# Deformable sum of a four-stage convolution block: sixteen 32x32 tiles for the products, slots built in pairs

## The chip, the cores and the metric

The kernel runs on one core of a Trainium2 chip. The metric is the device time of one execution in microseconds (us), the median of the runs. The core's engines are PE (TensorE: matmuls; its weight loads are shown as PEld), DVE (VectorE), ACT (ScalarE), POOL (GpSimd) and SP (SyncE, which issues DMAs).

## The reference

The input x has 16 images of 64 channels and 16x16 pixels. Four blocks follow each other, each added to x after a group norm over pairs of channels: a focal modulation block (L0), a deformable convolution (L1), a graph-like block (L2: a softmax over similarities of 4096 nodes) and a convolution with binary weights and inputs (L3). The change lies in L1:

```python
value = xf @ vp_w.T + vp_b                       # 8 groups of 8 channels
om = depthwise3x3(x) @ om_w.T + om_b             # per group: 9 taps x (offset y, offset x, mask)
py = y + base_y + off_y;  px = x + base_x + off_x
y0, x0 = floor(py), floor(px);  ty, tx = py - y0, px - x0
# bilinear gather of value at (y0, x0), (y0, x0+1), (y0+1, x0), (y0+1, x0+1); zero outside the image
out = einsum('nhwgk,nhwgkc->nhwgc', mask, sampled)
x = x + out @ op_w.T
```

## The kernel before, in words

**Layout.** In the deformable part a partition is an image column (x, 16 of them) of a group (8), and the free dimension holds the 16 rows times 16 images, 256 numbers, of one channel or one map.

**The sum over windows.** Offsets are small, so a tap reaches only a window of 5x5 neighbours. The bilinear weight of a neighbour is a product of a hat in y, a hat in x and the mask. ACT makes the hats out of the maps (`row_y` and `hats_x`, lines 747 to 818; maps are turned by DVE at L1115), POOL multiplies the hats in y with the masks (`mask_hats`, L587) and then with the hats in x (`fold_rows`, L597; three instructions per fold, each 128x768). There are nine folds (`FOLDS`), of which DVE makes the first (L1125). They lie in five buffers (`folds`); one of them covers `sizes_y`, which ACT's check of the offsets still reads (L814, semaphore "over"), so POOL waits for that check before fold 3 (L619).

A **slot** s is one of the 25 neighbours (by, bx), taken row by row in the order `ROWS` = 0, 4, 1, 3, 2. Its weights are the sum of 1 to 9 terms, the same slices of folds moved along x by a matmul with a shift matrix (`add_term`, L1497: 64x64 tiles of PE's array, 256 columns). Taps 1, 3, 5 and 7 are stored with the halves of the partitions swapped, which takes tiles off the diagonal. Each slot has two halves, i = 0 and 1, by the rows of the array that add to it. `build_slots(t)` (L1502) adds the first half of slot t + 1 and the second of slot t, after a wait on "slot_half" for PE's own earlier half, since both write one bank. Four banks of PSUM (4 to 7) hold the slots.

**The products.** For every slot DVE multiplies the values by the slot's weights, in two instructions of 128x1024 (L1145, hh = 0 and 1: four channels each), which read the values in `vpad`, padded by two rows of zeros above and below, at `by` rows, and write one of five buffers (`ring`). PE then adds each product to the sum in banks 0 to 3, moved along x by a shift matrix or the identity (`accumulate`, L1476 to L1487: 2x2 tiles of 64x64 with 512 columns; the off-diagonal tiles bring the two halves to their places). Every float32 matmul shows in the trace as two instructions, each with a weight load.

**The order on PE** (L1537 to L1548): builds -1, 0, 1; a warm-up of six small matmuls; then for every slot p: `accumulate(p, 0)`, `build_slots(p + 2)`, `accumulate(p, 1)`. DVE waits for "slot_ready" of p (L1137) and for room in the ring (L1144); from p = 12 and at 21 it reduces the offset check and makes a flag that would start a slow path for large offsets (L1136, L1140; PE's part is L1545). After the last product DVE turns the sum (L1155) and PE applies op_w (k2, L1559), whose weights SP brings in eight DMAs (`raw2`, L453).

## Time and profile before

| what | us |
|---|---|
| three timings | 318.33, 318.22, 316.47 |
| median | 318.22 |
| the profiled execution | 316.38 |
| its span, first to last instruction | 314.6 |
| PE, DVE, ACT, POOL busy in it | 283.5, 269.0, 168.3, 119.2 |

The span is what the profile's times count from; some 1.8 us lie around it. Shares of busy time are averages over stages with different limits. The deformable sum lies between 120 and 188 us.

### The profile page before, as it was taken

The page shows a single profiled execution, that of the slowest core. Times are in us where ns is not written, and L with a number is a line of the kernel's source. Part 1 is how long each engine was busy: PE and PEld are TensorE (multiplying, and loading weights), DVE is VectorE, ACT ScalarE, POOL GpSimd, SP SyncE. Part 2 cuts the span into 40 slices and gives each one's busy share as a digit, 9 for nine tenths or more (in the row PEclk, how much of TensorE's full clock was granted, in tenths as well). Part 3 has the DMA queues.
Part 4 walks back from the last instruction along what each step waited for, and adds up shares of the span by engine and source line. Part 5 has one row for each costly group of instructions (what it writes and reads, how often), then busy time and mean ns, then how long its engine had stood idle before and what let it go on. Part 6 is the DMA issues. An engine that isn't in the chain of part 4 may idle for free.

```text
span 314.6 us, 6089 instructions
## 1 busy us (share of the span) xinstructions
PE 283.5 (90%) x2294; PEld 172.7 (55%) x2294; DVE 269.0 (85%) x404; ACT 168.3 (53%) x302; POOL 119.2 (38%) x163
## 2 busy tenths in 40 slices
PE   7788999589699999999999999569999999998995
PEld 7435997337354444567886644464433344357662
DVE  6789999798977599999988666984999999999763
ACT  1399563024250999940000003597889888999221
POOL 4003999983710669989997007000000000000000
PEclk9999999989999999999999999979999999999999
DMA  3421000000000000000000000353000000000003
GB/s 117 124 95 47 32 5 0 2 1 0 2 1 0 0 0 2 0 2 2 3 0 2 2 1 2 134 135 135 0 0 0 0 0 0 0 2 0 2 3 133
DMA packets 6462, 7.78 MB, mean 25 GB/s; under 512 B 2084, under 2 KB 4644, under 8 KB 6436
## 3 DMA queue, kind: packets, MB, share of 16 engines
q1 hardware_dynamic: 5684, 6.78, 6.9%
q10 hardware_dynamic: 752, 0.65, 0.7%
q8 instruction: 17, 0.28, 0.4%
q14 instruction: 9, 0.07, 0.1%
HBM read 4.28 MB, written 2.10 MB: 20 GB/s over the span
## 4 chain that ended last, share of the span: by engine, by line
PE 65%; DVE 13%; issue 10%; ACT 8%; ACTq 3%; DVEq 0%
PE ps L1483 15%; PE ps L1346 14%; PE ps L1360 9%; PE ps L1601 8%; PE ps L1497 6%; PE ps L1381 4%; ACT arena L886 3%; PE ps L1684 3%; ACT arena L869 2%; ACTq L393 2%; PE ps L1581 2%; ACT arena L667 1%; DVE arena L1261 1%; DVE arena L1244 1%; PE ps L1661 1%
## 5 line engine op out<-in xcount | busy, mean ns | idle before, releaser
L1601 PE MATMUL ps<-arena 128*128 (+1 forms) x256 | 63.3, 380 | 6.4 <-ACT arena L869 5.0
L869 ACT ACTIVATE arena<-ps 128x2048 f32<-128x2048 f32 x32 | 60.1, 1879 | 8.0 <-PE ps L1601 8.0
L1601 PEld LDWEIGHTS ps<-arena 128*128 (+1 forms) x256 | 24.3, 97 | 40.7 <-issue 14.1
L597 POOL TENSOR_TENSOR arena<-arena 128x768 f32<-128x768 f32 x21 | 40.2, 1950 | 4.8 <-ACT arena L772 4.6
L1244 DVE TENSOR_TENSOR arena<-arena 128x1024 f32 (+3 forms) x34 | 36.6, 1153 | 4.0 <-ACT arena L869 4.0
L1145 DVE TENSOR_TENSOR turns<-arena,ps 128x1024 f32<-128x1024 f32 x30 | 35.2, 1216 | 1.5 <-PE ps L1497 1.5
L1346 PE MATMUL ps<-turns,k 128*128 128x512 f32 x80 | 34.8, 593 | 0.1
L1483 PE MATMUL ps<-turns,shift 64*64 64x512 f32 x200 | 33.5, 592 | 0.0
L1360 PE MATMUL ps<-arena 64*64 64x240 f32 (+3 forms) x576 | 29.7, 361 | 4.2 <-issue 2.6
L1261 DVE TENSOR_TENSOR arena<-arena 128x1024 f32<-128x1024 f32 (+13 forms) x30 | 32.2, 1153 | 0.3
L1497 PE MATMUL ps<-arena,shift 64*64 64x256 f32 x192 | 30.6, 379 | 0.1
L831 ACT ACTIVATE xs<-ps 128x512 f32<-128x512 f32 x2 | 1.2, 596 | 55.1 <-DVE stats L1169 55.1
L1360 PEld LDWEIGHTS ps<-arena 64*64 64x64 f32 x576 | 24.9, 133 | 9.7 <-issue 5.4
L1381 PE MATMUL ps<-ident 128*128 128x128 f32 x186 | 25.1, 298 | 1.6 <-POOL ident L492 1.6
L1145 DVE TENSOR_TENSOR arena<-arena,ps 128x1024 f32<-128x1024 f32 x20 | 23.7, 1216 | 2.8 <-PE ps L1497 2.8
L1346 PEld LDWEIGHTS ps<-turns,k 128*128 128x128 f32 x80 | 15.1, 190 | 19.6 <-issue 18.7
L1381 PEld LDWEIGHTS ps<-ident 128*128 128x128 f32 x186 | 24.3, 212 | 2.9 <-POOL ident L492 1.6
L1483 PE MATMUL ps<-arena,shift 64*64 64x512 f32 x120 | 23.3, 595 | 0.0
L587 POOL TENSOR_TENSOR arena<-arena 128x768 f32<-128x768 f32 x9 | 16.3, 1830 | 17.4 <-ACT arena L778 17.4
L1115 DVE STREAM_TRANSPOSE arena<-ps 128x512 f32<-128x512 f32 x16 | 15.8, 1068 | 6.3 <-PE ps L1346 6.3
L1497 PEld LDWEIGHTS ps<-arena,shift 64*64 64x64 f32 x192 | 16.0, 133 | 8.8 <-issue 5.9
L1483 PEld LDWEIGHTS ps<-turns,shift 64*64 64x64 f32 x200 | 13.9, 133 | 5.1 <-issue 2.7
(239 smaller groups left out, 515.0 us busy)
## 6 DMA issues: line engine op xcount, KB each, us to landing
scratch_x<-xs SPq DMA_DIRECT2D x4, 256.0 KB
arena<-arena SPq DMA_DIRECT2D x2, 512.0 KB, 3.3
out<-arena SPq DMA_DIRECT2D x4, 256.0 KB, 2.1
xs<-in_x SPq DMA_DIRECT2D x8, 64.0 KB
xs<-in_x ACTq DMA_DIRECT2D x8, 64.0 KB
arena<-in_toep SPq DMA_DIRECT2D x1, 448.0 KB, 5.5
arena<-in_toep SPq DMA_DIRECT2D x1, 320.0 KB, 3.0
raw<-in_pw SPq DMA_DIRECT2D x8, 40.0 KB
```

The costliest lines, as they stand in the source:

```text
L587: pool.tensor_tensor(out=v, in0=v, in1=maps_of(MASK, dy), op=ALU.mult).then_inc(sem("masked"), 1)
L597: pool.tensor_tensor(out=view(folds[i % len(folds)], dx * 3 * PX, [(PX, 3), (1, PX)]), in0=view(hy, (by - dy) * W + (dy * 3 + dx) * PX, [( ...
L869: act.activation(E[k], ps[:, (k % 2) * 2048:(k % 2 + 1) * 2048], ACT.Exp, scale=0.5 / SPLIT ** 2, accum_out=rowsum[:, bass.ds(i, 1)]).then ...
L1145: dve.tensor_tensor(out=view(ring[m % RING], 0, [(512, 2), (PX, 2), (1, PX)]), in0=view(vpad, 2 * hh * 320 + by * HW, [(4 * 320, 2), (320, ...
L1244: dve.tensor_tensor(out=cc, in0=cc, in1=E[k][:, lo * P:hi * P], op=ALU.add).then_inc(sem(name), 1)
L1261: dve.tensor_tensor(out=cc, in0=cc, in1=E[k][:, lo * P:(lo + n) * P], op=ALU.add).then_inc(sem(name), 1)
L1346: ins = pe.matmul(dst, w[:, (c2 * nset + s) * P:(c2 * nset + s + 1) * P], view(src, h * 1024 + c2 * PX, [(512, 2), (1, PX)]), start=(c2 == ...
L1360: ins = pe.matmul(view(bank(b0 + i), y0 * HW, [(1, (y1 - y0) * HW)], 64 * j, 64), view(wt, (slot * k + dy + r) * 64, [(1, 64)], 64 * i, 64 ...
L1381: ins = pe.matmul(bank(b, P), ident, ident, start=True, stop=True)
L1483: ins = pe.matmul(view(bank(2 * i + hh), 0, [(1, 512)], 64 * j, 64), view(w, 64 * i, [(1, 64)], 64 * i, 64), view(ring[(2 * p + hh) % RING ...
L1497: return pe.matmul(slot(s, 64 * j, 64), view(w, 64 * i, [(1, 64)], 64 * i, 64), view(folds[f % len(folds)], col * PX, [(1, PX)], 64 * i, 6 ...
L1601: ins = pe.matmul(bank(b0 + q), w, m[:, bass.ds(i * P + 512 * q, 512)], start=(t == 0), stop=(t == 1 and q > 0))
```

## The change

The values are no longer padded (`values_x`), and products and product matmuls cover only columns of rows inside the image (`inside`): 224 of 256 for by = 0 and 4, 240 for 1 and 3. Two memsets on DVE clear what the first products leave out. `accumulate` uses 32x32 tiles, 4x4 of them, with up to 256 columns; this puts the channels in another order (`chunk_of`), which the DMAs of `raw2`, now sixteen, follow. Slots are built in groups (`GROUPS`, mostly pairs) in two stages, in the first of which the first slot gets its half 0 and the second its half 1; a group is built after the calls of the group two before it. The warm-up before the products goes. On ACT the first offset check (L814) moves behind the hats in x of the middle row; POOL waits for it before folds 4 and 5 instead of fold 3, as fold 4 has the buffer now, and makes fold 6 before the last masks. Left out below: the same renaming in the slow path, which does not run here.

```diff
@@ -139,7 +139,7 @@
         omX = cut(0, 32 * PX)
-        vpad = cut(8192, 2560)
+        values_x = cut(8192, FULL)
         hx = cut(20992, 3 * TAPS * PX)
@@ -148,16 +148,22 @@
         ring = [turns[:, 2304 + c * 1024:3328 + c * 1024] for c in range(3)] + [cut(19968, 1024), cut(6912, 1024)]
-        RING, SLOTS, ROW, LEAD = len(ring), 25, 5, 2
+        RING, SLOTS, ROW = len(ring), 25, 5
+        GROUPS = [(s, s + 1) for s in range(0, 20, 2)] + [(20,), (21,), (22, 23), (24,)]
         A = sb("A", 3 * PX)
...
         FOLDS = [(by, dy) for by in ROWS for dy in range(3) if 0 <= by - dy < 3]
-        folds = [cut(10752 + c * 2304, 2304) for c in range(4)] + [turns[:, 0:2304]]
+        folds = [cut(10752 + c * 2304, 2304) for c in range(3)] + [turns[:, 0:2304], cut(17664, 2304)]
...
-            return (None, 3 + dx, 6 + dx, 10 + 2 * dx, 17 + 3 * dx)[row] + 1
+            return (None, 3 + dx, 6 + dx, 10 + 2 * dx, 19 + 2 * dx)[row] + 1
+
+        def inside(by):
+
+            y0 = max(0, 2 - by) * HW
+            return y0, PX - abs(by - 2) * HW, (by - 2) * HW
         SWAPPED = (1, 3, 5, 7)
@@ -204,6 +210,10 @@
             return view(ps, (4 + s % 4) * 512, [(1, PX)], p0, n)
+
+        def chunk_of(i, j):
+
+            return 4 * ((i ^ j) // 2) + (i ^ j) % 2
...
...
@@ -446,12 +456,11 @@
                                  ).then_inc(sem("map_bias_in"), 16)
-            for half in range(2):
-                for c4 in range(2):
-                    for sh in range(2):
-                        row = (c4 + 2 * sh) * 8 + 4 * (sh ^ half)
-                        sp.dma_start(raw2[64 * half + 32 * c4 + 16 * sh:64 * half + 32 * c4 + 16 * sh + 16, :],
-                                     dram(pw2, row * 128, [(128, 4), (0, 4), (1, 128)])).then_inc(sem("raw2_in"), 16)
+            for j in range(4):
+                for i in range(4):
+                    p, row = 32 * j + 8 * i, 8 * i + chunk_of(i, j)
+                    sp.dma_start(raw2[p:p + 8, :], dram(pw2, row * 128, [(2 * 128, 2), (0, 4), (1, 128)])
+                                 ).then_inc(sem("raw2_in"), 16)
@@ -538,7 +547,7 @@
             last.then_inc(sem("k1_maps"), 1)
-            pool.wait_ge(sem("raw2_in"), 128)
+            pool.wait_ge(sem("raw2_in"), 256)
             pool.tensor_tensor(out=view(k2, 0, [(4, 128), (1, 4)]), in0=view(raw2, 0, [(1, 128), (0, 4)]),
@@ -567,9 +576,6 @@
-
-            pool.wait_ge(sem("x1_ready"), 8)
-            pool.memset(view(vpad, 0, [(320, 8), (288, 2), (1, 2 * HW)]), 0.0).then_inc(sem("vpad_zero"), 1)
@@ -616,17 +622,18 @@
             mask_hats(0, 1)
-            pool.wait_ge(sem("over"), 1)
             pool.wait_ge(sem("hats_x"), 3)
...
             pool.wait_ge(sem("masked"), 8)
+            pool.wait_ge(sem("over"), 1)
             fold_rows(4, 5)
+            fold_rows(6)
             mask_hats(1, 1)
             pool.wait_ge(sem("masked"), 9)
-            fold_rows(6, 7, 8)
+            fold_rows(7, 8)
             pool.wait_ge(sem("window_done"), 1)
@@ -811,11 +818,11 @@
             row_y(1, below, above)
-            act.activation(beyond[:, 0:W], sizes_y, ACT.Relu, bias=minus_one[:, :],
-                           accum_out=over[:, 0:1]).then_inc(sem("over"), 1)
             act.wait_ge(sem("maps_turned"), 16)
...
             rest_of_x(1)
+            act.activation(beyond[:, 0:W], sizes_y, ACT.Relu, bias=minus_one[:, :],
+                           accum_out=over[:, 0:1]).then_inc(sem("over"), 1)
             act.wait_ge(sem("hats_x"), 3)
@@ -1097,9 +1104,8 @@
                 dve.wait_ge(sem("value_bias"), 2 + 2 * (nq // 2))
-                dve.transpose(cols(vpad, 2 * HW, 20 * HW, nq), to_rows_in(omN[1], nq)).then_inc(sem("v0_ready"), 1)
-
-            dve.wait_ge(sem("vpad_zero"), 1)
+                dve.transpose(cols(values_x, 0, PX, nq), to_rows_in(omN[1], nq)).then_inc(sem("v0_ready"), 1)
+
             turn_values(0)
@@ -1118,6 +1124,8 @@
             turn_maps(1, 0)
+            for hh in range(2):
+                dve.memset(view(ring[hh], 0, [(PX, 4), (1, 2 * HW)]), 0.0).then_inc(sem("ring_zero"), 1)
             turn_maps(1, 1)
@@ -1138,13 +1146,16 @@
                     dve.tensor_scalar(flag[0:1, :], bank(5)[0:1, PX:PX + 1], 0.0, None, ALU.is_gt).then_inc(sem("flag"), 1)
+                y0, n, dy = inside(by)
                 for hh in range(2):
                     m = 2 * p + hh
+                    if m == RING - 1:
+                        dve.wait_ge(sem("maps_turned"), 16)
                     if m >= RING:
                         dve.wait_ge(sem("window_added"), m - RING + 1)
-                    dve.tensor_tensor(out=view(ring[m % RING], 0, [(512, 2), (PX, 2), (1, PX)]),
-                                      in0=view(vpad, 2 * hh * 320 + by * HW, [(4 * 320, 2), (320, 2), (1, PX)]),
-                                      in1=view(slot(p), 0, [(0, 2), (0, 2), (1, PX)]), op=ALU.mult).then_inc(sem("window_prod"), 1)
+                    dve.tensor_tensor(out=view(ring[m % RING], y0, [(512, 2), (PX, 2), (1, n)]),
+                                      in0=view(values_x, 2 * hh * PX + y0 + dy, [(4 * PX, 2), (PX, 2), (1, n)]),
+                                      in1=view(slot(p), y0, [(0, 2), (0, 2), (1, n)]), op=ALU.mult).then_inc(sem("window_prod"), 1)
             dve.wait_ge(sem("flag"), 1)
@@ -1478,15 +1489,16 @@
                 w = ident if bx == 2 else shift[bx]
-                for i in range(2):
-                    for j in range(2):
-                        ins = pe.matmul(view(bank(2 * i + hh), 0, [(1, 512)], 64 * j, 64),
-                                        view(w, 64 * i, [(1, 64)], 64 * i, 64),
-                                        view(ring[(2 * p + hh) % RING], 512 * (i ^ j), [(1, 512)], 64 * i, 64),
-                                        start=(p == 0), stop=(p == SLOTS - 1))
+                y0, n, _ = inside(ROWS[p // ROW]) if p else (0, PX, 0)
+                for j in range(4):
+                    for i in range(4):
+                        ins = pe.matmul(view(bank(i), hh * PX + y0, [(1, n)], 32 * j, 32),
+                                        view(w, 32 * i, [(1, 32)], 32 * i, 32),
+                                        view(ring[(2 * p + hh) % RING], PX * (i ^ j) + y0, [(1, n)], 32 * i, 32),
+                                        start=(p == 0 and hh == 0), stop=(p == SLOTS - 1 and hh == 1))
                 ins.then_inc(sem("window_added"), 1)
-            def add_term(s, i, swapped, n):
+            def add_term(s, i, swapped, n, begins):
@@ -1496,30 +1508,30 @@
                                  view(folds[f % len(folds)], col * PX, [(1, PX)], 64 * i, 64),
-                                 start=(n == 0 and (i == 0 or other == 0)),
-                                 stop=(n == mine - 1 and (i == 1 or other == 0)))
-
-            def build_slots(t):
-
-                if t + 1 == 0:
-                    pe.wait_ge(sem("fold_first"), 1)
-                elif t + 1 < SLOTS and t + 1 >= ROW and (t + 1) % ROW < 3:
-                    row, dx = divmod(t + 1, ROW)
-                    pe.wait_ge(sem("folded"), folded_of(row, dx))
-                upper = [terms(t + 1, sw) if t + 1 < SLOTS else [] for sw in (False, True)]
-                lower = [terms(t, sw) if t >= 0 else [] for sw in (False, True)]
-                last = {}
-                if t >= 0:
-                    pe.wait_ge(sem("slot_half"), t + 1)
-                for n in range(max(len(l) for l in upper + lower)):
-                    for s, i, l, sw in ((t + 1, 0, upper, False), (t + 1, 0, upper, True), (t, 1, lower, True),
-                                        (t, 1, lower, False)):
-                        if n < len(l[sw]):
-                            last[i] = add_term(s, i, sw, n)
-                if t + 1 < SLOTS:
-                    last[0].then_inc(sem("slot_half"), 1)
-                if t >= 0:
-                    last[1].then_inc(sem("slot_ready"), 1)
+                                 start=(n == 0 and (begins or other == 0)),
+                                 stop=(n == mine - 1 and (not begins or other == 0)))
+
+            def add_halves(group, stage):
+
+                for n in range(TAPS):
+                    for s, i in zip(group, (stage, 1 - stage)):
+                        for sw in (i == 1, i == 0):
+                            if n < len(terms(s, sw)):
+                                ins = add_term(s, i, sw, n, stage == 0)
+                return ins
+
+            def build_slots(k):
+
+                group = GROUPS[k]
+                for s in group:
+                    row, dx = divmod(s, ROW)
+                    if s == 0:
+                        pe.wait_ge(sem("fold_first"), 1)
+                    elif row and dx < 3:
+                        pe.wait_ge(sem("folded"), folded_of(row, dx))
+                add_halves(group, 0).then_inc(sem("slot_half"), 1)
+                pe.wait_ge(sem("slot_half"), k + 1)
+                add_halves(group, 1).then_inc(sem("slot_ready"), len(group))
@@ -1534,18 +1546,19 @@
             pe.wait_ge(sem("maps_turned"), 12)
-            for t in range(-1, LEAD):
-                build_slots(t)
+            build_slots(0)
+            build_slots(1)
             pe.wait_ge(sem("maps_turned"), 16)
-            warm_up(6, 0)
-            for p in range(SLOTS):
-                accumulate(p, 0)
-                if p + LEAD == 20:
+            pe.wait_ge(sem("ring_zero"), 2)
+            for k, group in enumerate(GROUPS):
+                for p in group:
+                    accumulate(p, 0)
+                    accumulate(p, 1)
+                if 17 in group:
                     pe.wait_ge(sem("over_rows"), 1)
                     pe.matmul(bank(5)[0:1, PX:PX + 1], oversum, ones[:, 0:1], start=True, stop=True).then_inc(sem("over_all"), 1)
-                if p + LEAD < SLOTS:
-                    build_slots(p + LEAD)
-                accumulate(p, 1)
+                if k + 2 < len(GROUPS):
+                    build_slots(k + 2)
             pe.wait_ge(sem("flag"), 1)
...
             with pe.If(far == 1):
```

## Rows read from the trace of the kernel before

**Rows 1.** The page, chain that ended last: by engine, by line.
```profile
PE 65%; DVE 13%; issue 10%; ACT 8%; ACTq 3%; DVEq 0%
PE ps L1483 15%; PE ps L1346 14%; PE ps L1360 9%; PE ps L1601 8%; PE ps L1497 6%; PE ps L1381 4%; ACT arena L886 3%; PE ps L1684 3%; ACT arena L869 2%; ACTq L393 2%; PE ps L1581 2%; ACT arena L667 1%; DVE arena L1261 1%; DVE arena L1244 1%; PE ps L1661 1%
```

**Rows 2.** By stretches: length, busy of PE, PEld, DVE, ACT, POOL; PEclk, DMA share, GB/s.
```profile
150.00:160.00 10.00, 10.00 (x125) 8.14 (x121) 9.80 (x9) 0.00 (x0) 9.92 (x6) 1.00 0.01 2
160.00:170.00 10.00, 10.00 (x125) 7.19 (x120) 8.72 (x9) 0.00 (x0) 10.00 (x7) 1.00 0.01 2
170.00:180.00 10.00, 10.00 (x130) 6.70 (x124) 6.97 (x7) 0.00 (x0) 1.11 (x1) 1.00 0.01 2
180.00:188.00 8.00, 8.00 (x68) 3.66 (x61) 4.71 (x5) 0.00 (x0) 0.00 (x0) 1.00 0.00 0
62.00:66.00 4.00, 3.68 (x6) 1.46 (x6) 3.90 (x7) 1.90 (x3) 3.41 (x7) 0.57 0.00 0
205.00:209.00 4.00, 2.90 (x29) 2.93 (x30) 3.45 (x6) 4.00 (x7) 0.00 (x0) 0.57 0.56 144
```

**Rows 3.** Timelines of PE and its loads: start, us, what, count, idle before.
```profile
120.58 0.19 PEld L1497 LDWEIGHTS ps<-arena,shift 64*64 64x64 f32 x2 [0.76 <-issue]
121.28 0.20 PEld L1497 LDWEIGHTS ps<-arena,shift 64*64 64x64 f32 x6 [0.51 <-PE ps L1497]
...
124.54 0.21 PEld L1483 LDWEIGHTS ps<-turns,shift 64*64 64x64 f32 x8
...
168.60 0.19 PE L1545 MATMUL ps<-ones,sm 128*1 128x1 f32 x2
...
185.24 2.25 PE L1483 MATMUL ps<-arena,shift 64*64 64x512 f32 x13
...
294.13 3.69 PE L1661 MATMUL ps<-arena,ident 128*32 128x256 f32 x64 [0.48 <-DVE arena L1281]
...
296.96 0.86 PE L1661 MATMUL ps<-arena,ident 128*32 128x256 f32 x12
297.75 0.82 PE L1381 MATMUL ps<-ident 128*128 128x128 f32 x5
```

**Rows 4.** Timeline of DVE.
```profile
106.96 2.03 DVE L1115 STREAM_TRANSPOSE arena<-ps 128x512 f32<-128x512 f32 x2 [1.45 <-PE ps L1346]
...
122.55 3.47 DVE L1145 TENSOR_TENSOR turns<-arena,ps 128x1024 f32<-128x1024 f32 x3
...
188.14 2.51 DVE L1155 STREAM_TRANSPOSE turns<-ps 128x512 f32<-128x512 f32 x4 [2.55 <-PE ps L1483]
```

**Rows 5.** Groups by form: count, busy us, mean ns, idle before.
```profile
L1145 DVE TENSOR_TENSOR turns<-arena,ps 128x1024 f32<-128x1024 f32 x30 | 35.2, 1216 | 1.5 <-PE ps L1497 1.5
...
L1145 DVE TENSOR_TENSOR arena<-arena,ps 128x1024 f32<-128x1024 f32 x20 | 23.7, 1216 | 2.8 <-PE ps L1497 2.8
...
L1244 DVE TENSOR_TENSOR arena<-arena 128x1024 f32 x16 | 19.5, 1221 | 4.0 <-ACT arena L869 4.0
...
L1244 DVE TENSOR_TENSOR arena<-arena 128x896 f32 x16 | 17.4, 1086 | 0.0
```

**Rows 6.** One line, L1497: ns min/median/max, first and last start, forms.
```profile
L1497 PE MATMUL ps<-arena,shift x192: 376/376/427, 120.6 to 182.8; 64*64 64x256 f32 x192
```

**Rows 7.** Timeline of POOL.
```profile
59.93 1.04 POOL L542 TENSOR_TENSOR k<-raw,fold 128x512 f32<-128x512 f32 x1
...
135.14 5.39 POOL L597 TENSOR_TENSOR arena<-arena 128x768 f32<-128x768 f32 x3 [2.21 <-ACT arena L772]
...
155.01 16.10 POOL L597 TENSOR_TENSOR arena<-arena 128x768 f32<-128x768 f32 x9
```

**Rows 8.** Timeline of ACT.
```profile
128.29 2.20 ACT L814 ACTIVATE small<-arena,minus_one 128x2304 bf16<-128x2304 f32 x1
130.40 0.19 ACT L814 ACTIVATION_READ_ACCUMULATOR small<-arena,minus_one 128x1 f32 x1
```

**Rows 9.** Timeline of SP's queue.
```profile
29.45 5.43 SPq L453 DMA_DIRECT2D raw<-in_pw  x8
```

12 lines of the change are left out of this document (6 added, 6 removed).

## Prediction, made before the changed kernel ran

> **What bounds the kernel now.** I read the page first, for the lines that carry the chain, then the table by stretches for the stage that the change touches, then the timelines of the four engines there. The reader is to see this. The chain lies on PE for 65% of the span, and two of its lines are the change's own, L1483 (products added) and L1497 (slots built): 15% and 6% of 314.6 us [rows 1]. They run from 120.58 us to 185.24 + 2.25 = 187.49 us, 66.9 us [rows 3]; in the stretches from 150 on PE is busy all the time at a granted clock of 1.00 [rows 2]. DVE is busy until 160, then for 8.72 and 6.97 us of ten and 4.71 of eight [rows 2]. So DVE carries the first 35 us, and PE the last 30, where slots have more terms; the two totals lie close together.
>
> PE's own sum shows it full. A 256-column float32 matmul is two instructions; in the 32-column tiles of L1661, 64 of them take 3.69 us, which is (3.69 - 0.38)/63 = 53 ns each, four at a time, so a round of four takes 4 x 53, about 0.21 us; I use 0.216 [rows 3]. A product call now is 2 x 2 matmuls of 512 columns in four 64x64 tiles: two passes of 0.43, 0.86 us. The slots' halves, taken per build as twice the largest of the four tiles' lists, make 112 rounds. 50 x 0.86 + 112 x 0.216 = 67.2 us, against 66.9 measured. DVE's: products follow each other every (3.47 - 1.216)/2 = 1.13 us [rows 4, 5], 50 of them 56.5 us, with 1.5 + 2.8 us of waits for slots [rows 5].
>
> **The change, part by part.**
> *Products on DVE.* Rows by = 0 and 4 keep 224 of 256 columns, 1 and 3 keep 240, 2 all. An instruction of 1024 elements costs 1221 ns and one of 896 costs 1086 (L1244) [rows 5], 1.05 ns an element, so products come every 0.995, 1.06 and 1.13 us: 20 x 0.995 + 20 x 1.06 + 10 x 1.13 = 52.4 us, 4.1 less.
> *Product calls on PE.* Each becomes 16 matmuls of 32x32 tiles with n columns, 32 instructions with their weight loads. If all sixteen tiles run at once, a call is two passes of n/256 x 0.216: 0.38 to 0.43, 0.40 on average, so 20 us in place of 43. The trace shows no sixteen tiles. What it shows: four column tiles that each read their own stream run at full rate (53 ns, above), and in a fresh burst eight weight loads of different tiles, with four matmuls among them, start within 0.21 - 0.13 = 0.08 us, 11 ns apart at most [rows 3]; 32 such in a call are 0.35 us, under 0.40. Bounds: 0.40 by that rate, and 0.83 from the two one-column matmuls at 168.60, both to one tile, which take 164 ns each and 0.19 us together, so start 26 ns apart (x 32) [rows 3]. No row has columns pass faster, so none less than 0.38. I take 0.40, since the calls go round different tiles and the nearest rows are L1661's and the burst.
> *Slots.* The same 324 matmul instructions, now in 14 groups of one or two slots, each in two stages with a wait on PE's own semaphore between. The largest list of a tile, doubled, for both stages gives 4, 8, 4, 8, 4, 8, 12, 4, 12, 8 rounds for the ten pairs and 8, 12, 20, 8 for (20), (21), (22,23), (24): 120 rounds, 25.9 us. Each own wait costs what the first builds show: two rounds from 120.58, next load 121.28, 0.70 - 0.43 = 0.27 us, of which the old order later hid nearly all under products [rows 3]. 14 x 0.27 = 3.8 us.
> *Changes of tile shape.* Products are now 32x32 and slots 64x64, so PE changes shape 27 times; before, only at L1545. The row at 297.75 (L1381 after L1661) prices one: the last 32-column matmul starts at 296.96 + 0.86 - 0.38 = 297.44, the next in another shape 0.31 later, 0.09 more than a round; the first load is uncovered for another 0.05 (a first matmul of L1497 takes 427, the others 376 ns) [rows 3, 6]. 0.14 each, 3.9 us. From both sides: 0 (hidden under a wait for DVE) and 0.5 each. The Trainium skill ("TensorEngine Tiling (Array Packing)", Key Properties) says that changing the tiling mode drains the engine; the row agrees, with 0.09 us.
> *PE's total:* 20 + 25.9 + 3.8 + 3.9 = 53.6 us, beside DVE's 52.4. They take turns, though: products of a group wait for its slots, and group k + 2 is built only after group k's calls.
> *Offset check on ACT.* L814 (2.20 + 0.19 us, at 128.29) goes behind the x hats, so the last of L772 ends 2.2 us earlier, and POOL's row 3, which waited 2.21 us for it until 135.14, starts at 132.94 [rows 7, 8]. POOL then has no idle time in either order: its end at 171.11 becomes 168.9, and the pairs of folds that slots 20, 21 and 22 need come at 161.8, 165.3 and 168.9 (1.79 each, from 155.01, 9 in 16.10) [rows 7]. fold_rows(4, 5) now waits for the check, which ends near 135.2, before POOL gets there (140.1).
> *At nothing:* 16 issues for raw2 instead of 8 (eight more in 5.4 us on SP, to about 40 us; POOL wants them at 59.9) [rows 7, 9]; two memsets of 128 elements, put where DVE waits 1.4 us per pair of transposes [rows 4]; the padding memset and its wait; the six warm-ups, which stood while the first products were made; DVE's wait at its fifth product for its own transposes, ended before. If the cover of the memsets were gone they would cost some 0.3 us.
>
> **The hand-over, step by step.** First product at 122.55 as now. Slots 0 to 9: 20 x 0.995 to 142.45; slots 10 to 19: 20 x 1.06 to 163.7. Each group must be ready before: build = 0.14 + rounds x 0.216 + 0.27, and 0.22 until DVE sees it. The tightest is (16, 17): the calls of 12 and 13 end at 151.5, ready at 154.7, wanted at 155.2. No wait until here.
> Slot 20: folds at 161.8 and 0.06, + 0.14 + 1.73 + 0.27 + 0.22 = 164.2; products to 166.4. Slot 21: PE has four calls of (18, 19) after that build, 1.6 us, from 164.0 to 165.7; + 3.2 = 168.9; products to 171.2. Slots 22, 23: two calls to 169.7, + 0.14 + 4.32 + 0.27 + 0.22 = 174.7; products to 179.2. Slot 24 ready at 177.8; products to 181.5. Last call and its end: + 0.7 = 182.2 us, against 187.50. Gain 5.3 us: of the 23 us that PE is spared, most only turns PE's work into waits for DVE, and 6.5 us of DVE waits at slots 20 to 22 stay. What follows starts at 182.8 rather than 188.14 and moves rigidly.
> The profiled execution took 316.38 (span 314.6): 311.1. The three timings are 318.33, 318.22, 316.47. Two stretches at a mean clock of 0.57 over 4 us (62 to 66, 205 to 209) are (1 - 0.57) x 4/0.5 = 3.4 us at the lower, half level (1.2 GHz) each [rows 2], worth up to 1.7 us: about the distance between the timings. I add half of 1.84 us for the median: **312.0 us**.
>
> **The rivals.**
> A. *Sixteen tiles start one after another* (slower). If a matmul can start only some 26 ns after the last one, as at 168.60 [rows 3], a call is 0.83 us and PE's total 75.2 us. PE then never waits: 120.6 + 75.2 + 0.4 = 196.2, 8.7 us later than now, 325 us. It decides where 120.6 + 33.6 + 50 calls reach 187.5: from about 0.65 us a call, 20 ns an instruction; at 0.75 it costs some 5 us. For it: no long run here has matmuls starting more often than the 53 ns of L1661 [rows 3], and now 32 must start in 0.40 us, and an instruction stream this dense is shown nowhere. Against: those streams were bound by columns, and the burst at 124.54. The Trainium skill states both: a floor of about 25 ns start to start ("TensorE: Matmul & The Clock Gate", Wait — 56ns, not 53.3ns?) and about 4 ns per tile when tiles are packed (same page, Part 3). By the first this rival holds, by the second the forecast; no row here settles it for sixteen.
> B. *Changes of shape and own waits cost more*: at 0.5 us each PE needs 41 x 0.5 = 20.5 us for them, 120.6 + 20 + 25.9 + 20.5 = 187.0, and with a wait for folds 187.9: no change, about 317 us for this execution, 318 for the median. For it: two such things per group, where PE is late from slot 20 on. Against: the rows say 0.14 and 0.27.
> C. *Tiles overlap only partly*: at 0.6 us a call PE's 63.6 us end at 184.2, and with some 1.4 us of waits for folds and products at 185.6: gain 1.9, 315.4 us.
> D. *The check's move brings nothing*: POOL as late as now, 2.2 us, and all from slot 20 on with it: gain 3.1 us, 314.2 us.
>
> **How the numbers follow.** A measurement of this kernel tells about 1% from no change. Forecast 0.68; D 0.06; C 0.07; B 0.04; A 0.15. Faster by over 1% (under 315.0): 0.73, from the forecast and most of D; same (315.0 to 321.4): 0.12, from B, C and the rest; slower 0.15, A. The forecast's own range is 309 to 315; down, a missing stretch of low clock (1.7) and hidden shape changes (1.5). The range for 8 in 10 is 308.5 to 320, leaving out full A.
>
> **What would show it.** Calls of 32 matmuls taking 0.40 us; products at 995 to 1130 ns pitch; POOL's last fold at about 169; DVE waits of some 2.5 us before slot 21 and 3.5 before 22; the last product call ending near 182. Wrong if DVE waits for room in the ring (for L1483's successor) rather than for slots, or if the matmuls start 20 ns or more apart.

## The result, and the profile after

The change gains a third of a per cent: 317.01 us median (20 runs, 314.90 to 318.49) against 318.11 us (20 runs, 316.33 to 318.88), a ratio of 0.9963, 95% interval 0.9945 to 0.9981. The forecast was 312.0 us, a gain of 6.2 us; the medians show 1.1. The profiled execution after has a span of 315.8 us against 314.6, longer, though the median is shorter; what is longer lies outside the stage, as told below.

The page of the kernel after, its chain that ended last, by engine and by line:

```profile
PE 55%; ACT 13%; DVE 12%; issue 11%; POOL 5%; ACTq 3%; DVEq 0%; POOLq 0%
PE ps L1371 9%; PE ps L1357 9%; PE ps L1509 8%; PE ps L1495 8%; PE ps L1614 8%; PE ps L1392 4%; POOL arena L603 3%; ACT arena L893 3%; PE ps L1697 3%; ACT arena L876 2%; PE ps L1440 2%; POOL arena L593 2%; ACTq L403 2%; ACT arena L674 1%; DVE arena L1272 1%
```

L1495 is now the products' line (before L1483), L1509 the slots' (before L1497), L1156 the products on DVE, L603 the folds, L1166 the transposes that end the stage. The products fell from 15% of the span to 8%, but the slots rose from 6% to 8% [rows 1]. Inside the stage the chain is still PE's. Here is that chain, in order of time, from the fold that the third group of slots waits for on; the columns are start, length, what:

```profile
127.06 1.83 POOL arena L603
128.94 0.67 PE ps L1509 x4
...
156.03 1.48 PE ps L1509 x20
157.55 1.53 PE ps L1509 x20
159.08 2.58 PE ps L1495 x119
...
180.49 1.10 issue
```

From 128.94 to 180.43 there is nothing in it but PE's two lines, two one-column matmuls and gaps of 0.04 to 0.07 us; behind that it goes over DVE's last products. The forecast had PE wait for DVE here until slot 20, at about 162. The stretches say the same (columns as in [rows 2], and the first two answer to stretches there):

```profile
150.00:160.00 10.00, 9.85 (x355) 6.08 (x344) 9.05 (x9) 0.00 (x0) 9.92 (x7) 1.00 0.02 4
...
170.00:180.00 10.00, 9.88 (x211) 5.74 (x200) 3.45 (x4) 0.00 (x0) 0.32 (x1) 1.00 0.02 5
...
60.00:70.00 10.00, 7.85 (x17) 3.13 (x17) 9.55 (x21) 2.19 (x4) 8.20 (x20) 0.66 0.01 2
```

DVE's timeline shows where it has to wait for slots (in brackets, idle before and who ended it), which answers to [rows 4]:

```profile
123.90 3.05 DVE L1156 TENSOR_TENSOR turns<-arena,ps 128x896 f32<-128x896 f32 x3
...
144.09 3.28 DVE L1156 TENSOR_TENSOR turns<-arena,ps 128x960 f32<-128x960 f32 x3 [0.18 <-PE ps L1509]
...
149.58 1.15 DVE L1156 TENSOR_TENSOR arena<-arena,ps 128x960 f32<-128x960 f32 x1 [1.08 <-PE ps L1509]
...
159.13 1.15 DVE L1156 TENSOR_TENSOR turns<-arena,ps 128x960 f32<-128x960 f32 x1 [0.94 <-PE ps L1509]
...
174.31 0.14 DVE L1148 TENSOR_SCALAR flag<-ps 1x1 int32<-1x1 f32 x1 [3.26 <-PE ps L1509]
...
180.45 1.22 DVE L1156 TENSOR_TENSOR arena<-arena,ps 128x1024 f32<-128x1024 f32 x1 [3.74 <-PE ps L1509]
181.59 3.48 DVE L1156 TENSOR_TENSOR turns<-arena,ps 128x1024 f32<-128x1024 f32 x3
...
188.90 0.72 DVE L1166 STREAM_TRANSPOSE turns<-ps 128x512 f32<-128x512 f32 x1 [1.56 <-PE ps L1495]
```

The stage, from the first product to the first of the ending transposes, took 188.90 - 123.90 = 65.00 us, against 188.14 - 122.55 = 65.59 before [rows 4] and a forecast of 182.8 - 122.55 = 60.3. It began 1.35 us later. Ahead of it lie more stretches at TensorE's lower clock: the row for 60 to 70 above has a mean clock of 0.66, that is (1 - 0.66) x 10/0.5 = 6.8 us at 1.2 GHz, where the execution before had 3.4 us [rows 2]; two more such stretches of 3.4 us lie at 13 and 85. They change from one execution to the next: three of the kernels below run the same instructions ahead of the stage as this one and began it at 122.2, 122.8 and 125.2 us. So I compare the stage's length, which this leaves out, as well as the medians.

Last, PE's weight loads, where the cause shows (start, length, count, idle before):

```profile
159.01 0.98 PEld L1495 LDWEIGHTS ps<-arena,shift 32*32 32x32 f32 x64 [0.39 <-issue]
159.90 1.30 PEld L1495 LDWEIGHTS ps<-turns,shift 32*32 32x32 f32 x64
161.59 0.63 PEld L1509 LDWEIGHTS ps<-arena,shift 64*64 64x64 f32 x12 [0.39 <-issue]
...
163.75 0.23 PEld L1495 LDWEIGHTS ps<-turns,shift 32*32 32x32 f32 x32 [0.39 <-DVE turns L1156]
163.97 0.76 PEld L1495 LDWEIGHTS ps<-arena,shift 32*32 32x32 f32 x32
164.64 0.70 PEld L1495 LDWEIGHTS ps<-arena,ident 32*32 32x32 f32 x32
165.25 0.69 PEld L1495 LDWEIGHTS ps<-turns,ident 32*32 32x32 f32 x32
...
166.44 0.20 PEld L1509 LDWEIGHTS ps<-arena,shift 64*64 64x64 f32 x4
...
171.16 0.63 PEld L1509 LDWEIGHTS ps<-arena,shift 64*64 64x64 f32 x8 [0.39 <-issue]
...
174.19 1.01 PEld L1495 LDWEIGHTS ps<-turns,shift 32*32 32x32 f32 x64 [0.39 <-issue]
175.61 0.14 PEld L1509 LDWEIGHTS ps<-arena,ident 64*64 64x64 f32 x2 [0.41 <-issue]
```

Four calls of 240 columns, with the change of shape behind them, fill 161.59 - 159.01 = 2.58 us; the forecast was 4 x 0.405 + 0.14 = 1.76. The loads of the third and fourth call of the next group (164.64, 165.25) begin 0.67 and 0.61 us after those of the call ahead of them. In the records of the single matmuls of the group at 159.01, the second call starts 0.43 us behind the first, the third and fourth 0.63 and 0.60 us behind the ones ahead of them, and the fourth takes 0.98 us with the change of shape. So only a call that is first goes at about 0.40 us. The row at 174.19 is a group of two calls with 256 columns, those of slot 20; with the change of shape it takes 175.61 - 174.19 = 1.42 us. The three rows of L1509 behind the group of four (166.44, 171.16, 175.61) are the starts of the builds of slots 20, 21 and 22. The last part needs these rows.

### The profile page after: what moved, and what is told of

It reads as the page before. It is cut to its first block, busy times and chain, and to the rows that moved or that the text cites. A ratio compares the mean times of both kernels' runs of the same rounds, so it can differ in the third digit from the quotient of the medians.

```text
span 315.8 us, 8465 instructions
## 1 busy us (share of the span) xinstructions
PE 285.4 (90%) x3482; PEld 167.2 (53%) x3482; DVE 264.5 (84%) x406; ACT 168.6 (53%) x302; POOL 118.6 (38%) x162
## 4 chain that ended last, share of the span: by engine, by line
PE 55%; ACT 13%; DVE 12%; issue 11%; POOL 5%; ACTq 3%; DVEq 0%; POOLq 0%
PE ps L1371 9%; PE ps L1357 9%; PE ps L1509 8%; PE ps L1495 8%; PE ps L1614 8%; PE ps L1392 4%; POOL arena L603 3%; ACT arena L893 3%; PE ps L1697 3%; ACT arena L876 2%; PE ps L1440 2%; POOL arena L593 2%; ACTq L403 2%; ACT arena L674 1%; DVE arena L1272 1%
## 5 line engine op out<-in xcount | busy, mean ns | idle before, releaser
L603 POOL TENSOR_TENSOR arena<-arena 128x768 f32<-128x768 f32 x18 | 34.7, 1950 | 2.7 <-ACT arena L779 2.4
L1371 PE MATMUL ps<-arena 64*64 64x240 f32 (+3 forms) x576 | 31.3, 375 | 3.8 <-issue 2.3
L1156 DVE TENSOR_TENSOR turns<-arena,ps 128x896 f32<-128x896 f32 (+2 forms) x30 | 32.5, 1127 | 2.0 <-PE ps L1509 2.0
L1371 PEld LDWEIGHTS ps<-arena 64*64 64x64 f32 x576 | 26.1, 138 | 9.8 <-issue 5.0
L1156 DVE TENSOR_TENSOR arena<-arena,ps 128x896 f32<-128x896 f32 (+2 forms) x20 | 21.9, 1127 | 4.8 <-PE ps L1509 4.8
L593 POOL TENSOR_TENSOR arena<-arena 128x768 f32<-128x768 f32 x9 | 16.2, 1819 | 19.1 <-ACT arena L785 19.1
L1509 PE MATMUL ps<-arena,shift 64*64 64x256 f32 x168 | 21.5, 396 | 0.9 <-POOL arena L603 0.3
L1495 PE MATMUL ps<-turns,shift 32*32 32x240 f32 (+2 forms) x800 | 19.5, 371 | 0.3 <-DVE turns L1156 0.3
L1357 PE MATMUL ps<-arena 128*128 128x512 f32 x24 | 12.3, 677 | 2.4 <-DVE arena L941 2.4
L1495 PEld LDWEIGHTS ps<-turns,shift 32*32 32x32 f32 x800 | 10.7, 103 | 6.4 <-DVE turns L1156 1.9
L535 POOL TENSOR_TENSOR k<-raw,fold 128x96 f32<-128x96 f32 (+3 forms) x28 | 13.9, 527 | 0.0
```

What stands on the lines that cost most here:

```text
L593: pool.tensor_tensor(out=v, in0=v, in1=maps_of(MASK, dy), op=ALU.mult).then_inc(sem("masked"), 1)
L603: pool.tensor_tensor(out=view(folds[i % len(folds)], dx * 3 * PX, [(PX, 3), (1, PX)]), in0=view(hy, (by - dy) * W + (dy * 3 + dx) * PX, [( ...
L1156: dve.tensor_tensor(out=view(ring[m % RING], y0, [(512, 2), (PX, 2), (1, n)]), in0=view(values_x, 2 * hh * PX + y0 + dy, [(4 * PX, 2), (PX ...
L1357: ins = pe.matmul(dst, w[:, (c2 * nset + s) * P:(c2 * nset + s + 1) * P], view(src, h * 1024 + c2 * PX, [(512, 2), (1, PX)]), start=(c2 == ...
L1371: ins = pe.matmul(view(bank(b0 + i), y0 * HW, [(1, (y1 - y0) * HW)], 64 * j, 64), view(wt, (slot * k + dy + r) * 64, [(1, 64)], 64 * i, 64 ...
L1495: ins = pe.matmul(view(bank(i), hh * PX + y0, [(1, n)], 32 * j, 32), view(w, 32 * i, [(1, 32)], 32 * i, 32), view(ring[(2 * p + hh) % RING ...
```

## The experiments

Two questions were open: why a call behind another takes 0.6 us, and whether that alone ate the gain. The stage's length and the length of a four-call group (from its first weight load to the first of the next slots) are the two measures. Single executions of one and the same order of calls differ by up to 0.6 us in the first (65.00, 64.37 and 64.38 below), and in the second only in two groups, of which more at the end.

### Fewer columns in each call

In the kernel after, each product matmul behind the first slot has 128 columns.

```diff
-                y0, n, _ = inside(ROWS[p // ROW]) if p else (0, PX, 0)
+                y0, n = (64, 128) if p else (0, PX)
```

> The changed kernel, but every product matmul except slot 0's covers only 128 of its 224 to 256 columns (the other half of the sum is left out; DVE's products are whole). In the changed kernel a product call that follows another takes 0.60 to 0.65 us start to start, not the 0.40 forecast, and within it matmuls start 17 ns apart. Theory S (supply: PE gets one load and one matmul per 17 ns, whatever their columns, once the queue of instructions that waited is used up): calls in a backlog stay at 0.53 to 0.60 us, the stretch from the first product to the first turning transpose (65.0 us in the changed kernel) shortens by 0 to 2 us. Theory C (columns: the sixteen streams don't run together at full rate): calls go with the columns to about 0.33 us, and the stretch shortens by 4 to 5 us, as the forecast had it.

The stage took 60.46 us (314.74 us in one execution). A group:

```profile
156.01 0.80 PEld L1495 LDWEIGHTS ps<-arena,shift 32*32 32x32 f32 x64 [0.39 <-DVE turns L1156]
156.72 0.92 PEld L1495 LDWEIGHTS ps<-turns,shift 32*32 32x32 f32 x64
157.84 0.21 PEld L1509 LDWEIGHTS ps<-arena,shift 64*64 64x64 f32 x8 [0.20 <-issue]
```

157.84 - 156.01 = 1.83 us. The columns of eight passes went from 8 x 0.2025 = 1.62 us to 0.86, by 0.76; the group by 0.75. Columns count in full, and what stands beside them stays. The stage did what theory C said; the call did neither: (1.83 - 0.16)/4 = 0.42 us, below S and above C.

The same with 32 columns:

```diff
-                y0, n, _ = inside(ROWS[p // ROW]) if p else (0, PX, 0)
+                y0, n = (112, 32) if p else (0, PX)
```

> As e4, with 32 columns per product matmul instead of 128 (seven eighths of the sum left out). e4's four calls of a group took 1.83 us from the first matmul to the build behind them, the changed kernel's 2.58. Theory S: the first call's 64 instructions lie ready in the queue, the other 192 come at 8.3 ns each, 1.6 us: with 32 columns the four still take 1.8 us. Theory C: they shrink with the columns, to 0.9 to 1.2 us (32 matmuls 7 ns apart, as the first of each call start).

321.75 us, and the stage took 66.38, but PE's clock fell inside it: in the stretch below (columns as above) it is granted 0.66 on the mean, so for part of it PE was at 1.2 GHz. The time of this run says nothing on calls.

```profile
138.00:150.00 12.00, 10.88 (x324) 6.34 (x320) 10.25 (x11) 0.57 (x2) 11.92 (x7) 0.66 0.02 4
```

A group at full clock does:

```profile
158.99 0.64 PEld L1495 LDWEIGHTS ps<-arena,shift 32*32 32x32 f32 x64 [0.39 <-DVE turns L1156]
159.54 0.68 PEld L1495 LDWEIGHTS ps<-turns,shift 32*32 32x32 f32 x64
160.25 0.21 PEld L1509 LDWEIGHTS ps<-arena,shift 64*64 64x64 f32 x8
```

128 matmuls and 128 loads in 1.26 us, 10 ns for each pair. So neither a floor of 26 ns from start to start (rival A) nor a fixed supply of instructions at 1.83 us a group is what holds the calls.

### Fewer tiles in each call

Eight of the sixteen tiles, then twelve (the same edit with `range(3)` and `j < 3`):

```diff
-                for j in range(4):
+                for j in (range(2) if p else range(4)):
...
-                                        start=(p == 0 and hh == 0), stop=(p == SLOTS - 1 and hh == 1))
+                                        start=(p == 0 and hh == 0), stop=(hh == 1 and p == (SLOTS - 1 if j < 2 else 0)))
```

> The changed kernel, but after slot 0 only 8 of the 16 tiles of a product call are issued (j = 0 and 1, whole columns; half of the sum is left out). Theory S (supply): 16 instructions with loads instead of 32 take 16 x 17 = 0.27 us, below the columns' 0.40, so calls take 0.40 us and the stretch shortens from 65.0 to about 60 us. Theory C (sixteen streams share something): eight streams would also go at 0.40 or somewhat under, the same as S; but a limit inside one tile or in the order of high and low passes would leave the call at 0.6 us and the stretch at 65.

The stage took 60.50 us (312.88 us in one execution).

```profile
156.26 0.58 PEld L1495 LDWEIGHTS ps<-arena,shift 32*32 32x32 f32 x32 [0.39 <-issue]
156.89 0.76 PEld L1495 LDWEIGHTS ps<-turns,shift 32*32 32x32 f32 x32
158.04 0.63 PEld L1509 LDWEIGHTS ps<-arena,shift 64*64 64x64 f32 x12 [0.39 <-issue]
...
160.43 0.35 PEld L1495 LDWEIGHTS ps<-arena,shift 32*32 32x32 f32 x16
160.83 0.35 PEld L1495 LDWEIGHTS ps<-arena,ident 32*32 32x32 f32 x16
161.24 0.35 PEld L1495 LDWEIGHTS ps<-turns,ident 32*32 32x32 f32 x16
```

A group is 1.78 us, and calls start 0.40 and 0.41 us apart: columns and the change of shape, nothing else. This is also the cleanest test of the forecast's hand-over: with calls at the cost that it assumed, the stage is 60.5 us, where it had worked out 60.3.

> The changed kernel with 12 of the 16 tiles of each product call after slot 0 (j = 0 to 2; a quarter of the sum is left out). The four calls of a group with 240 columns, from first matmul to the build, took 2.58 us with sixteen tiles and 1.78 us with eight; with 128 and 32 columns and sixteen tiles 1.83 and 1.27 to 1.47, which fits neither a fixed supply of instructions (S) nor columns alone (C). Theory W (window): a tile's next weights are fetched ahead only if their load is near enough in the order of instructions; with sixteen tiles a tile's next load comes 64 instructions later and is not fetched ahead, with twelve 48 later and it is: the group takes 1.8 us, the stretch some 60.5 us. Theory A (additive): every matmul adds 7.4 ns to its pass: 8 x (0.20 + 12 x 0.0074) = 2.3 us, the stretch 62.5 to 63.5.

The stage took 61.21 us (313.38 us).

```profile
156.61 0.84 PEld L1495 LDWEIGHTS ps<-arena,shift 32*32 32x32 f32 x47 [0.39 <-issue]
...
157.36 1.04 PEld L1495 LDWEIGHTS ps<-turns,shift 32*32 32x32 f32 x47
158.79 0.62 PEld L1509 LDWEIGHTS ps<-arena,shift 64*64 64x64 f32 x12 [0.39 <-issue]
```

2.18 us, between the two expectations: both were too simple. The surcharge neither begins only with the sixteenth tile nor grows evenly from the first.

### Another order of the tiles

The two loops of a call changed places, so that neighbours in the order share rows of the array instead of columns.

```diff
-                for j in range(4):
-                    for i in range(4):
+                for i in range(4):
+                    for j in range(4):
```

> The changed kernel with the two loops over tiles swapped: the four tiles of one row group follow each other, not one of each row group. Theory S doesn't depend on the order: four calls stay at 2.5 to 2.7 us, the stretch at 65. If tiles of the same rows or the same columns get in each other's way (a rival for the cause), the calls change by over 0.3 us, in one direction or the other.

317.84 us, stage 64.38 us, groups 2.47 us at 224 columns and 2.58 at 240, as in the kernel after. This swap of the order doesn't matter.

### Both products of a slot in one matmul

Each of the 32 instructions now takes the columns of both products of a slot (2 x 240), so that a slot costs one call of 32 instead of two. The ring becomes three pairs of buffers, DVE waits for a pair at a time, and `A` moves into the ring's space, idle by then.

```diff
-        ring = [turns[:, 2304 + c * 1024:3328 + c * 1024] for c in range(3)] + [cut(19968, 1024), cut(6912, 1024)]
-        RING, SLOTS, ROW = len(ring), 25, 5
+        rings = [(turns, 2304, 1024), (turns, 4352, 1024), (arena, 6912, 13056)]
+        SLOTS, ROW = 25, 5
...
-                        ins = pe.matmul(view(bank(i), hh * PX + y0, [(1, n)], 32 * j, 32),
+                        t, col, apart = rings[p % 3]
+                        ins = pe.matmul(view(bank(i), y0, [(PX, 2), (1, n)], 32 * j, 32),
                                         view(w, 32 * i, [(1, 32)], 32 * i, 32),
-                                        view(ring[(2 * p + hh) % RING], PX * (i ^ j) + y0, [(1, n)], 32 * i, 32),
+                                        view(t, col + PX * (i ^ j) + y0, [(apart, 2), (1, n)], 32 * i, 32),
```

> The changed kernel with both products of a slot in one matmul per tile (twice 224 to 256 columns), so 32 instructions with their loads per slot and not 64; the columns, the groups, the tiles and the order of builds are the same; three pairs of buffers instead of five buffers. Theory S (a limit on instructions, with columns that wait on top): now a slot's call needs 32 x 17 = 0.54 us of supply and 0.80 us of columns, so it goes at 0.80 us, the 0.40 per product of the forecast; the stretch from the first product to the first turning transpose goes from 65.0 to 60.5 to 61.5 us and the kernel to a ratio of 0.983 to 0.988 against the one before. Theory C (sixteen streams of columns share something): a slot's call stays at 1.2 to 1.3 us and the stretch at 65 or, with fewer buffers, above.

313.86 us median (6 runs) against 317.83, ratio 0.9886 (0.9846 to 0.9926): this beats both kernels, since its interval lies below that of the kernel after, 0.9945 to 0.9981. The stage took 61.83 us. Ratio and stage stand just outside what theory S gave (0.983 to 0.988, 60.5 to 61.5 us) and far from theory C.

```profile
156.92 0.23 PEld L1496 LDWEIGHTS ps<-arena,shift 32*32 32x32 f32 x32 [0.39 <-DVE turns L1156]
157.35 0.10 PEld L1496 LDWEIGHTS ps<-turns,shift 32*32 32x32 f32 x1 [0.20 <-issue]
157.75 0.55 PEld L1496 LDWEIGHTS ps<-turns,shift 32*32 32x32 f32 x31 [0.30 <-issue]
159.09 0.62 PEld L1510 LDWEIGHTS ps<-arena,shift 64*64 64x64 f32 x12 [0.79 <-issue]
```

Two slots in 2.17 us, for the same columns that took 2.58. The reader sees how calls follow each other: the first call's 32 loads go out in 0.23 us; of the second call one load comes early, and the other 31 only when the first call's columns (4 x 0.2025 = 0.81 us) have run (157.75). DVE waits only before the flag, for slot 21, and before slot 22:

```profile
171.00 0.14 DVE L1148 TENSOR_SCALAR flag<-ps 1x1 int32<-1x1 f32 x1 [2.85 <-PE ps L1510]
...
176.79 2.35 DVE L1156 TENSOR_TENSOR turns<-arena,ps 128x1024 f32<-128x1024 f32 x2 [3.39 <-PE ps L1510]
```

### The old tiles, with the rest of the change

First the kernel before with one edit, the columns cut (products and calls; tiles of 64x64, values still padded):

```diff
+                y0, n = inside(by) if p else (0, PX)
...
-                        ins = pe.matmul(view(bank(2 * i + hh), 0, [(1, 512)], 64 * j, 64),
+                        ins = pe.matmul(view(bank(2 * i + hh), y0, [(PX, 2), (1, n)], 64 * j, 64),
```

> The kernel before with one part of the change alone: products and product matmuls only for columns inside the image (still 64x64 tiles, padded values, old order of slots). Theory: PE is full in that stage, so it gains what its calls lose, 50 x (0.86 - 0.80) = 3.1 us, DVE 4.1 us: the stretch from the first product to the first turning transpose goes from 65.6 to about 62.5 us and the kernel gains some 3 us, ratio about 0.990, more than the whole change gave. Rival: the gain of the change's columns was small for another reason (POOL's folds end at 171 in both): then the stretch stays above 64.5.

318.79 us (12 runs) against 318.0, ratio 1.0029 (1.0001 to 1.0058), the stage 66.62 us: no gain, where the theory had 3 us and its rival over 64.5 us of stage. Its waits say why, on DVE and at the end of POOL's folds:

```profile
175.38 0.15 DVE L1144 TENSOR_SCALAR flag<-ps 1x1 int32<-1x1 f32 x1 [4.24 <-PE ps L1503]
```

```profile
169.21 3.61 POOL L601 TENSOR_TENSOR arena<-arena 128x768 f32<-128x768 f32 x2
```

The last fold ends at 172.82, and slot 21 comes 2.6 us behind it. In the old order of building, PE finishes slot 21 only behind work for slot 22, which waits for the last folds. What DVE and PE save before that, they wait here. (The median's 0.8 us over the kernel before is at the edge of the interval; the profiled stage also holds 3.4 us of the lower clock at 173, so its length overstates the loss.)

Then the check moved and the warm-up removed as well, still in the old tiles (the check's lines on ACT and POOL as in the change, with a buffer for the fold that this needs):

```diff
-            pool.wait_ge(sem("over"), 1)
             pool.wait_ge(sem("hats_x"), 3)
...
-            warm_up(6, 0)
```

> e1 with the offset check moved behind the x hats and the six warm-up matmuls gone, still in 64x64 tiles. The warm-ups delay the first call by 0.9 us behind its product and PE is full after it; folds come 2.2 us earlier. Theory: stretch 60.5 to 62 us, kernel 4 to 5 us under the kernel before, ratio about 0.986. Rival: PE's total alone sets the end, then only the warm-ups' 0.9 us come on top of e1.

315.3 us (12 runs), ratio 0.9925 (0.9896 to 0.9955), the stage 62.88 us: a gain, but short of the theory's 0.986 and 60.5 to 62. DVE's wait, and the folds end at 169.03:

```profile
170.67 0.15 DVE L1144 TENSOR_SCALAR flag<-ps 1x1 int32<-1x1 f32 x1 [1.84 <-PE ps L1503]
```

The folds end 3.8 us earlier (of which 1.74 are this execution's earlier start of the stage, 122.56 against 124.30), and the wait shrinks by 2.4. So three parts of the change (the columns, the check, the warm-up), without its tiles and pairs, gain more than the whole change does: 2.7 us of the median against 1.1, and a stage shorter by 1.5 to 2.1 us, though the intervals of the two ratios overlap slightly (one reaches up to 0.9955, the other down to 0.9945). What the check and the warm-up give each, no run separates.

The third, the kernel after with calls back in four 64x64 tiles and the slots still in pairs, with `raw2` filled in the old order of channels:

```diff
-                for j in range(4):
-                    for i in range(4):
-                        ins = pe.matmul(view(bank(i), hh * PX + y0, [(1, n)], 32 * j, 32),
+                for i in range(2):
+                    for j in range(2):
+                        ins = pe.matmul(view(bank(2 * i + hh), y0, [(PX, 2), (1, n)], 64 * j, 64),
```

> The changed kernel with product calls in four 64x64 tiles as before (columns cut, groups and stages as changed, no change of tile shape). Calls 0.80 us, so PE has 50 x 0.80 + 25.9 + 3.8 = 69.7 us and the stretch is 69 to 70.5 us against 65.0. It tells what the sixteen tiles give within the new order: 5 us at calls of 0.62, where the forecast needed 10.

319.09 us, the stage 67.20: slower, by less than expected, because without a change of shape the first rounds of a build run in between the last matmuls of the calls (the trace has them alternate from 151.43 to 151.65, for one), which the expectation charged as if they stood apart. Set beside the kernel before this one, 62.88 us, which has the same tiles, cut and check but the old way of building (and padded values and fold 6 in its old place), the pairs cost 4.3 us of stage; the small tiles give back 67.20 - 65.00 = 2.2. (One execution each.)

### Columns and check within the changed kernel

All 256 columns again in products and calls; the values are read without their shift in y.

```diff
-                y0, n, dy = inside(by)
+                y0, n, dy = 0, PX, 0
...
-                y0, n, _ = inside(ROWS[p // ROW]) if p else (0, PX, 0)
+                y0, n = 0, PX
```

> The changed kernel with all 256 columns in every product and product matmul (the values are taken unshifted in y, so the shift in y is left out). DVE gets 4.1 us more work, PE 50 x 0.027 = 1.3 us. Theory: PE's total is what binds from slot 10 on, so the cut on DVE is worth little: the stretch goes from 65.0 to 66 to 67.5 us. Rival: DVE still carries the first half, and its 4.1 us come through in full: 69 us.

319.36 us, stage 67.02: the cut is worth 2.0 us of the stage. Then the check put back ahead of the x hats (and POOL's waits left as they are), in the kernel after and in the one with both products in one matmul:

```diff
+            act.activation(beyond[:, 0:W], sizes_y, ACT.Relu, bias=minus_one[:, :],
+                           accum_out=over[:, 0:1]).then_inc(sem("over"), 1)
             act.wait_ge(sem("maps_turned"), 16)
             hats_x((3, 4, 5))
             rest_of_x(1)
-            act.activation(beyond[:, 0:W], sizes_y, ACT.Relu, bias=minus_one[:, :],
-                           accum_out=over[:, 0:1]).then_inc(sem("over"), 1)
```

> The changed kernel with the offset check back ahead of the middle row's x hats, so POOL's last fold is 2.2 us later, near 172.5. In the changed kernel PE starts the builds of slots 20, 21 and 22 (166.4, 171.2, 175.6) after their folds are there (some 163.2, 166.7, 170.3). Theory: PE has 1.6 us or more to spare on each but little for 22's, so the stretch grows by 0 to 0.7 us. Rival (my forecast's sum, with PE early): 2.2 us.

> e8 (both products in one matmul) with the check back in its old place. In e8 PE starts the builds of slots 20, 21 and 22 at 163.5, 167.9 and 172.0, and their folds are there at some 163.2, 166.7 and 170.3. So POOL 2.2 us later delays the first two: the stretch grows from 61.8 by 1.5 to 2.2 us, where in the changed kernel it was 0 to 0.7. Rival: nothing, if PE is what binds in e8 too.

POOL's third row of folds, in the kernel after, in it with the check back, and then the wait of DVE before slot 20 in the faster kernel with the check back:

```profile
134.38 5.41 POOL L603 TENSOR_TENSOR turns<-arena 128x768 f32<-128x768 f32 x3
```

```profile
134.74 5.40 POOL L603 TENSOR_TENSOR turns<-arena 128x768 f32<-128x768 f32 x3 [2.18 <-ACT arena L779]
```

```profile
165.97 1.22 DVE L1156 TENSOR_TENSOR arena<-arena,ps 128x1024 f32<-128x1024 f32 x1 [1.16 <-PE ps L1510]
```

The wait of 2.2 us comes back with the check, and against the first product POOL runs 2.0 us later (134.74 - 122.23 against 134.38 - 123.90). Yet the kernel after loses nothing by it (315.21 us, stage 64.37 against 65.00). In the faster kernel it costs 63.57 - 61.83 = 1.7 us of stage; the medians can't show it, as that kernel with the check back was run once (313.80 us, from a stage that began 1.6 us earlier). Its stage also holds 3.4 us of the lower clock, from 126.5. That doesn't make the 1.7 us: before the build of slot 20 PE's loads wait 1.12 us for POOL's fold, so the fold, not PE, sets when slot 20 comes:

```profile
163.72 0.19 PEld L1510 LDWEIGHTS ps<-arena,shift 64*64 64x64 f32 x4 [1.12 <-POOL turns L603]
```

The move pays only where PE is early enough to be waiting for folds.

## Why the prediction was wrong

**The step that failed** is one term, "two passes of n/256 x 0.216 ... 0.40 on average", for a call with sixteen tiles. The direction came out as forecast; the size did not, and the reason is in this term. Measured, a group of four calls is its columns and about 0.96 us more, whatever the columns (the last three rows are groups of two calls):

| tiles, columns | columns' passes, us | group, us | more |
|---|---|---|---|
| 16, 256 | 8 x 0.216 = 1.73 | 2.69 | 0.96 |
| 16, 240 | 8 x 0.2025 = 1.62 | 2.58 | 0.96 |
| 16, 128 | 0.86 | 1.83 | 0.97 |
| 16, 32 | 0.22 | 1.26 | 1.04 |
| 12, 240 | 1.62 | 2.18 | 0.56 |
| 8, 240 | 1.62 | 1.78 | 0.16 |
| 16, 256, a group of two calls | 4 x 0.216 = 0.86 | 1.42 | 0.56 |
| 12, 256, a group of two calls | 0.86 | 1.29 | 0.43 |
| 16, twice 240, a group of two calls | 1.62 | 2.17 | 0.55 |

0.16 of it is the change of shape, forecast at 0.14. The other 0.80 us belongs to the three calls behind the first, 0.27 each on average. They don't share it evenly: a group of two calls pays 0.40 us, as much with 256 columns as with twice 240, so the first call behind another costs 0.40 and each further one about 0.20. With twelve tiles two calls pay 0.27 and four 0.40; with eight tiles none pays. The mean call of a group of four is (2.58 - 0.16)/4 = 0.605 us. That is rival C's size, 0.6 us, which had 0.07; C's reading, that tiles overlap only in part, is nearer than A's floor of 26 ns, but neither said that the surcharge is added to the columns and grows with the tiles. The forecast's evidence was a burst: eight loads within 0.08 us [rows 3]. A burst of sixteen does as well as that here (32 loads within 0.23 us at 163.75). It says nothing on the second call, most of whose loads come only when the first call's columns have run. The Trainium skill ("TensorE: Matmul & The Clock Gate", Part 3) puts packing sixteen tiles at about 4 ns a tile, without saying what a second burst behind the first pays; the first call of a group comes near that, with matmuls 7 ns apart, and the ones behind it do not: theirs start mostly 17 ns apart.

**What the term does to the sum.** With 0.605 instead of 0.40, PE's sum becomes 53.6 + 50 x 0.205 = 63.8 us by my estimate (27 x 0.14 is 3.8 and not the 3.9 of the forecast, a slip of 0.1), and from slot 12 on a pair takes PE longer than DVE on average. PE's weight loads give it: the builds of slots 12 and 20 begin at 146.44 and 166.44, 20.0 us for eight slots, whose sixteen products take 16 x 1.06 = 17.0 on DVE. The build of slot 20 began at 166.44 instead of 161.86 + 1.35 = 163.2, those of 21 and 22 at 171.16 and 175.61 instead of 167.1 and 171.1: late by 3.2, 4.1 and 4.5 us, which is the gain that is missing (65.0 - 60.3 = 4.7). PE is the stage's bound from 129 to 180, not from 162. That this term is what holds the gain back is shown by the run with eight tiles, where calls cost 0.405 us and the stage took 60.50.

**What held.** Products: three in 3.05, 3.28 and 3.48 us; with 1.06, 1.15 and 1.22 us for one, a pitch of 0.995, 1.065 and 1.13. Builds of 12 and 20 rounds took 3.05 and 4.73 us, forecast 12 x 0.216 + 0.27 + 0.14 = 3.00 and 4.73. POOL's row 3 without its wait, at 134.38 (forecast 132.94 + 1.35), and the last fold's end near 170.3 (168.9 + 1.35). Waits of 2.46 and 3.34 us before slots 21 and 22 where calls cost 0.405 (the eight tiles' run), forecast 2.5 and 3.5. In the rows read nothing waits for the memsets or the sixteen DMAs, and without the warm-up the clock was full throughout the stage (1.00 in every stretch from 124 to 189); none of the three was undone by itself.

**Rivals.** A is false as a mechanism (10 ns a pair in the run with 32 columns), though its line of decision, 0.65 us a call, was close above what was measured, and the result, near no change, is what lies just short of it. B is false: change of shape and own wait measured as forecast. C had the size of the call and a gain of 1.9 us; the stage gained 0.6 to 1.2 and the medians 1.1. C charged 1.4 us for waits of PE; the first group of calls alone took 3.71 us against 2.47 for the second, as products came slower than calls, and the chain's 1.10 us at 180.49 comes on top. D's sentence, that the check's move brings nothing, is true of this kernel, for a reason that the forecast did not give: not that POOL runs as late as before, but that PE comes later than the folds.

**What stays open.** Why the second call's loads come late. The single records of the second call show one load early, at 0.23 us, the next at 0.43 and the third at 0.62, and only then the rest, 5 and 12 ns apart in turn. With twelve tiles five loads come early, with eight all eight, each 2 ns behind the start of the matmul that freed its tile. Two readings fit: the queue ahead of PE holds only so many instructions (a call of sixteen tiles is 64 with its loads, of twelve 48, of eight 32), so that loads behind it are not seen in time; or handing over the tiles costs something for each tile beyond eight (0.40 us over four calls for four more, 0.80 for eight more). The Trainium skill (same page, Architectural detail: the array is 16× 32×32, not 1× 128×128) gives 64 as the depth of that queue, from which weight loads can be pulled ahead. By that count sixteen tiles would pay and twelve would not, and here twelve pay half. No run separates the two, and neither says why the first call behind another pays more than the next. Nor is it settled why two groups of the profiled execution after took 2.79 us and not 2.47, which makes its stage 0.6 us longer than two others with the same calls.

## What to carry to other kernels

A burst in the trace gives the price of the first of a row of calls, not of those behind it: before a total is built from it, look for a row in which the same kind of call follows itself, and if there is none, widen the bound by what a hand-over could cost. Where float32 products are packed into sixteen 32x32 tiles, give each instruction all the columns that it can take: the extra cost hangs on how many calls follow each other (0.40 us for two, 0.80 for four) and not on their columns, so one matmul of 480 columns beats two of 240 (ratio 0.9886 against 0.9963). And where two engines hand work to each other and their forecast totals lie as close as 53.6 and 52.4 us here, ask which term would turn the order round, and by how little.
